# Attention 1 of a four-block transformer: the next pair's queries are made in four groups during the pair before, in a second buffer, and a loop round covers two pairs

## The diff under test

The tiles qhi and qlo get a second buffer in attention 1 (`qbufs`). The four groups of the next pair's queries go from unit 13 to units 5, 7, 9 and 11 (`ask_at`), on TensorE and on VectorE; they are written to the buffer that the current pair doesn't read (`1 - b`). Since the buffer is a constant of the code, the loop's round covers two pairs, and two pairs are written out ahead of the loop instead of one: `Fori(1, ng // 2)`, 7 rounds. The clearing of qhi and qlo at the stage's start covers both buffers. Attention 3 keeps one buffer and its order.

```diff
@@ -1053,7 +1053,10 @@
-            qhi, qlo = (st.sb(n, [CR, slots, width if full else P], F32R) for n in ("qhi", "qlo"))
+            qbufs = 2 if full else 1
+            qhi, qlo = (st.sb(n, [CR, qbufs, slots, width if full else P], F32R) for n in ("qhi", "qlo"))
+            ask_at = {5: 0, 7: 1, 9: 2, 11: 3}
@@ -1092,17 +1095,25 @@
-                for i in range(peel):
+                if full:
+                    for i in range(2):
+                        for u in range(nu):
+                            step(i, u, i)
+                    with eng.Fori(1, ng // 2) as j:
+                        for b in range(2):
+                            for u in range(nu):
+                                step(2 * j + b, u, b)
...
@@ -1174,14 +1185,16 @@
-                    if q == 0 and (not isinstance(i, int) or i > behind):
+                    if q == 0 and full and (not isinstance(i, int) or i > 1):
+                        pe.wait_ge(out_kept, i - 1)
+                    if q == 0 and not full and (not isinstance(i, int) or i > behind):
                         pe.wait_ge(out_kept, i - behind)
...
-                                m = pe.matmul(ps_s[:, k, 0:BK], part[:, h, at], cxt[:, h, w, keys],
+                                m = pe.matmul(ps_s[:, k, 0:BK], part[:, b, h, at], cxt[:, h, w, keys],
...
-                    n = nq * (i + behind + 1)
+                    n = nq * (i + (2 if full else behind + 1))
...
-                    if live(i, u, 0) and u == nu - 1:
+                    if full and live(i, u, 0) and u in ask_at:
+                        queries(i + 1, ask_at[u])
+                    if not full and live(i, u, 0) and u == nu - 1:
                         for q in range(nq):
                             queries(i + 1, q)
...
-                            views = [(qhi[:, :, cols], qlo[:, :, cols], q32[:, 0:hq * tg].rearrange(
+                            views = [(qhi[:, b, :, cols], qlo[:, b, :, cols], q32[:, 0:hq * tg].rearrange(
...
-                    if live(i, u, 0) and u == nu - 1:
-                        queries(i + 1)
+                    if full and live(i, u, 0) and u in ask_at:
+                        queries(i + 1, 1 - b, [ask_at[u]])
+                    if not full and live(i, u, 0) and u == nu - 1:
+                        queries(i + 1, 0, range(nq))
```

More of the change, by code:

```diff
@@ L1093, in steps @@
             def steps(eng, step):
-                for i in range(peel):
-                    for u in range(nu):
[L1097 to L1103, removed]
+                if full:
[6 more added lines that the diff above has]
+                                step(2 * j + b, u, b)
+                else:
+                    for i in range(peel):
+                        for u in range(nu):
+                            step(i, u, 0)
+                    with eng.Fori(peel, ng - 1) as i:
+                        for u in range(nu):
+                            step(i, u, 0)
+                    for u in range(nu):
+                        step(ng - 1, u, 0)
                 for u in range(4):
-                    step(ng, u)
+                    step(ng, u, 0)
             def live(i, u, lag):
@@ L1182, in queries, with scores @@
                     m.then_inc(q_made, 1)
-                def scores(i, u):
+                def scores(i, u, b):
                     v = nu * i + u
@@ L1251, in project, with step @@
                     m.then_inc(projected, 1)
-                def step(i, u):
+                def step(i, u, b):
                     if live(i, u, 0):
-                        scores(i, u)
+                        scores(i, u, b)
                     if live(i, u, 1):
@@ L1276, in _, with queries @@
             def _(dve):
-                def queries(i):
-                    for q in range(nq):
+                def queries(i, b, qs):
+                    for q in qs:
                         n = nq * i + q
@@ L1288, in queries @@
                             cols = slice(q * hq * L, (q + 1) * hq * L)
-                            views = [(qhi[:, :, cols], qlo[:, :, cols], q32[:, 0:hq * tg].rearrange(
+                            views = [(qhi[:, b, :, cols], qlo[:, b, :, cols], q32[:, 0:hq * tg].rearrange(
                                 "p (b c) -> p b c", b=slots))]
                         else:
-                            views = [tuple(x[:, h::2, P // 2 * h:P // 2 * h + L] for x in (qhi, qlo)) +
+                            views = [tuple(x[:, 0, h::2, P // 2 * h:P // 2 * h + L] for x in (qhi, qlo)) +
                                      (q32[:, 0:tg].rearrange("p (b c) -> p b c", b=slots)[:, h::2, :],)
@@ L1351, in _ @@
                 dve.wait_ge(ones_set, 4)
-                queries(0)
+                queries(0, 0, range(nq))
                 if not full:
```

## The program it belongs to

```python
def _L1_xattn_ref(x, context, Wq, Wk, Wv, Wo, bo):
    HEADS = 16
    DIM_HEAD = 64
    SCALE = DIM_HEAD ** (-0.5)
    q = (x @ Wq).reshape(B, N, HEADS, DIM_HEAD).transpose(0, 2, 1, 3)
    k = (context @ Wk).reshape(B, M, HEADS, DIM_HEAD).transpose(0, 2, 1, 3)
    v = (context @ Wv).reshape(B, M, HEADS, DIM_HEAD).transpose(0, 2, 1, 3)
    dots = jnp.einsum('bhnd,bhmd->bhnm', q, k) * SCALE
    attn = jax.nn.softmax(dots, axis=-1)
    out = jnp.einsum('bhnm,bhmd->bhnd', attn, v)
    out = out.transpose(0, 2, 1, 3).reshape(B, N, HEADS * DIM_HEAD)
    return out @ Wo + bo
```

## Where the time went without the edit

| | |
|---|---|
| time, median of 3 runs | 5362.53 us (5360.59 to 5368.59) |
| the profiled execution | 5364.85 us, its span 5363.1 us |
| TensorE busy over the span | 4418.4 us (82%) |
| VectorE busy over the span | 3413.8 us (64%) |
| mean granted TensorE clock | 0.887 of full |
| attention 1's main stage | from about 1374 to 3101 us of the span |

### Profiler output for the unedited kernel

One profiled execution on the slowest core, in us unless ns is written; L12 is line 12 of the kernel. 1 busy time (PEld: TensorE's weight loads), 2 busy tenths in 40 slices (PEclk: granted clock), 3 DMA queues, 4 the chain that ended last, 5 costly groups with the idle time before them and its releaser, 6 DMA issues. The chain is left out here.

```text
span 5363.1 us, 99725 instructions
## 1 busy us (share of the span) xinstructions
PE 4418.4 (82%) x34185; PEld 3753.2 (70%) x34185; DVE 3413.8 (64%) x5857; ACT 2278.9 (42%) x4584; POOL 1442.8 (27%) x1142
## 2 busy tenths in 40 slices
PE   5399999975789998998999838777599999987684
PEld 4277777763688888888888836565477777765573
DVE  4477777766655666566556637876677777765545
ACT  0166556552233333333333315554355656653341
POOL 0233333422110101011001006654433334323320
PEclk6599999987789998999999968887799999988887
DMA  7344444420110001000100020000144444420282
GB/s 237 96 92 107 101 93 107 95 49 9 45 27 21 21 17 26 21 21 17 27 20 21 4 63 0 0 0 1 40 102 102 93 108 100 98 54 24 49 181 55
DMA packets 190536, 314.81 MB, mean 59 GB/s; under 512 B 132372, under 2 KB 140870, under 8 KB 190406
## 3 DMA queue, kind: packets, MB, share of 16 engines
q1 hardware_dynamic: 186822, 294.71, 24.5%
q10 hardware_dynamic: 3584, 18.43, 0.9%
HBM read 146.07 MB, written 19.54 MB: 31 GB/s over the span
## 5 line engine op out<-in xcount | busy, mean ns | idle before, releaser
L1232 PE MATMUL a1m_ps_o<-a1m_cn,a1m_prob_t 125*128 125x97 f32 x5376 | 652.9, 279 | 0.2 <-issue 0.2
L1373 ACT ACTIVATE a1m_prob<-a1m_ps_s,a1m_neg_max 128x500 f32<-128x500 f32 x672 | 405.8, 675 | 557.1 <-DVE a1m_neg_max L1311 557.1
L1232 PEld LDWEIGHTS a1m_ps_o<-a1m_cn,a1m_prob_t 125*128 125x128 f32 x5376 | 640.8, 198 | 0.4 <-issue 0.4
L1308 DVE TENSOR_REDUCE a1m_bank_max<-a1m_ps_s 128x1 f32<-128x500 f32 x672 | 455.4, 678 | 145.6 <-PE a1m_ps_s L1198 144.1
L1162 POOL TENSOR_TENSOR a1m_cxt<-a1m_raw,g_zeros 98x1500 fp32r<-98x1500 f32 x32 | 86.7, 2711 | 1428.5 <-PE a1m_ps_s L1198 1384.9
L1198 PE MATMUL a1m_ps_s<-a1m_cxt,a1m_qhi 98*128 98x500 f32 x1344 | 436.1, 406 | 6.7 <-DVE a1m_qlo L1300 5.0
L818 ACT ACTIVATE a0m_prob_t<-a0m_ring 125x448 f32<-125x448 f32 x768 | 384.2, 546 | 106.0 <-PE a0m_ring L525 104.5
L818 ACT ACTIVATE a2m_prob_t<-a2m_ring 125x448 f32<-125x448 f32 x768 | 384.2, 547 | 105.2 <-PE a2m_ring L525 103.6
L725 DVE TENSOR_REDUCE a2m_bank_max<-a2m_ps_s 112x1 f32<-112x1000 f32 x256 | 302.5, 1182 | 157.4 <-PE a2m_ps_s L574 157.4
L725 DVE TENSOR_REDUCE a0m_bank_max<-a0m_ps_s 112x1 f32<-112x1000 f32 x256 | 302.5, 1182 | 153.9 <-PE a0m_ps_s L574 153.9
L1214 PE MATMUL a1m_ps_t<-g_ident,a1m_prob 128*125 128x128 f32 x2688 | 373.2, 275 | 1.1 <-ACT a1m_prob L1373 0.8
(11 more groups left out here) (787 smaller groups left out, 9926.3 us busy)
## 6 DMA issues: line engine op xcount, KB each, us to landing
a0m_ks<-a0m_k_hi SPq DMA_DIRECT2D x256, 187.5 KB
a2m_ks<-a2m_k_hi SPq DMA_DIRECT2D x256, 187.5 KB
a0m_ks<-a0m_k_lo SPq DMA_DIRECT2D x128, 187.5 KB
a2m_ks<-a2m_k_lo SPq DMA_DIRECT2D x128, 187.5 KB
ctx_t<-cprep_tr ACTq DMA_DIRECT2D x32, 562.5 KB
a0m_raw<-ctx_t SPq DMA_DIRECT2D x32, 562.5 KB
a1m_raw<-ctx_t SPq DMA_DIRECT2D x32, 562.5 KB
a2m_raw<-ctx_t SPq DMA_DIRECT2D x32, 562.5 KB
```

Source lines behind the costliest of these rows:

```text
L1232: m = pe.matmul(ps_o[at, 0:CO], prob_t[:, u % 2, t, at], cn[:, h, t, :], start=(t == 0), stop=(t == KT - 1))
L1308: dve.tensor_reduce(bank_max[:, s, k:k + 1], ps_s[:, k, 0:BK], AX.X, ALU.max).then_inc(bank_maxed, 1)
L1373: act.activation(prob[:, s, k * BK:(k + 1) * BK], ps_s[:, k, 0:BK], ACT.Exp, bias=neg_max[:, s:s + 1]).then_inc(exped, 1)
```

## A guess before measuring

TensorE was taken to bound attention 1's units, with idle waits and a low clock at pair ends. -136.9 - 63.2 + 3.1 + 6 = -191 us from 5364.85, less 2.3 to the runs' median, gave 5172 us; range 5155 to 5215.

## Measured

Faster: a run takes 3.2% less time than it did.

The changed kernel takes **5196.87 us** (median of 4 runs, 5187.81 to 5200.39). Beside it the kernel before took 5365.56 us (4 runs, 5360.59 to 5372.6). The ratio is 0.9682, 95% interval 0.9664 to 0.97: a gain of about 169 us (161 to 180 by the interval), where 191 were forecast. 5172 us was forecast, the range was 5155 to 5215. The profiled execution took 5194.94 us, its span is 5193.2 us.

What follows compares the result with a forecast made beforehand.

Steps and rivals of the forecast that it cites:

- The waits and the clock: Attention 1, pair ends: TensorE's idle before query matmuls goes, 136.9 us, and the low clock after it, 63.2 us.
- The query groups: Attention 1, TensorE: 64 groups at 0.93 us each stay, paid at the boundary before, so no difference.
- The clearing: Attention 1's start: VectorE clears qhi and qlo at twice the size, without cover, adding 3.1 us.
- VectorE's work at nothing: Units with queries: VectorE's three operations per group cost nothing, covered by its wait for the sums.
- The margin of 0.88 us: Units with queries: VectorE has 3.78 us until the reciprocal is released and needs 2.90 us.
- Rival (b): Units with queries: VectorE's work is not hidden, 64 x 1.63 = 104 us, so 5276 us; 7 in 100.
- The jump: Attention 1's loop: a two-pair round is fetched again at 6 jumps back, 1 us each, 6 us in all.
- The sequencer's lead of 2 us: TensorE: its sequencer handled a unit's first instruction 2 us before TensorE reached the scores, so the jump's lower bound is 0.
- the price of a packet: TensorE's instruction queue at a jump: a packet takes about 1.2 us, by the queue's busy share.
- the bound of 2.8: Jump back: upper bound per jump, a whole transfer of 4.8 us less the sequencer's 2 us.
- rival (a): Jump back: costs its upper bound and the clock, 6 x (2.8 + 3.95) = 40 us, so 5206 us; 14 in 100.
- the forecast's own bounds: Total time: 5155 with free jumps, hidden clearing and run spread; 5183 with 2.8 us at each jump.

Runs made afterwards that it cites:

- e1: The changed kernel with all 16 pairs of attention 1 written out, no loop and no jump back; 5156.41 us, ratio 0.9599 to the kernel before.
- e5: The changed kernel with two query groups a unit earlier (units 5 and 7 to 4 and 6); 5205.84 us, ratio 0.9694 to the kernel before.
- e2_four: The changed kernel with a loop round of four pairs instead of two, two taken jumps; 5178.66 us, ratio 0.9636 to the kernel before.
- e3_pad: The changed kernel with 50 more TensorE instructions ahead of the loop, from waits already met; 5174.15 us, ratio 0.964 to the kernel before.

## Afterwards

### Why the prediction was right, and what it mis-sized

**The waits and the clock.** Right. 16.23 us a pair went; over the 15 pair ends inside the stretch that is 243.5 us, less 64 groups of 0.78 = 49.9, which is 193.5. e1, which has only this part, measured 1666.21 - 1471.55 = 194.7.

**The query groups** were to cost 0.93 us each in their new places; they cost 0.78, which is 64 x 0.15 = 10 us better than forecast. The duration of a row was taken where the distance to the next start counts.

**The clearing**: +3.1 forecast. From the first clearing to the first neg_max it is 33.80 us now and 1404.66 - 1374.20 = 30.46 before: +3.3. The first clearing of the kernel before:

```profile
1374.20 1.55 DVE L1347 MEMSET a1m_qhi<- 98x1792 f32 x1 [1.15 <-PEq L70]
```

**VectorE's work at nothing**: right, but its reason was too narrow. The margin of 0.88 us is not what protects the time; e5 breaks it by 2.3 us, about as the prediction said (the reciprocal at 2207.45, 5.99 us behind neg_max, in place of the 3.71 us of an undisturbed group), and loses 1.1 us in the whole stretch. Rival (b), 104 us for a lost margin, could not have come about that way.

**The jump** is the mis-sized term: 6 x 1 = 6 us forecast, 34.8 measured. That the round is not kept and that the gap comes once in two pairs was right, and 15 packets come per round, where about a dozen were forecast. The sequencer's lead of 2 us was right too: the jump shown above began at 2149.2, and TensorE ran out of work at 2151.3. What failed is the price of a packet, "about 1.2 us" worked out from the queue's busy share. That is the packet's transfer alone, 0.96 us at the jump shown. A jump waits some 1.0 us before the transfer and 1.4 behind it too, 3.3 to 3.7 us in all by the sequencer's rows. The 3.34 us of this one, less the lead of 2.1, and 0.4 from its end to the scores make the first gap of 1.65. This still lies inside the bound of 2.8. Outside it lie the second packet, 0.81 us, and the clock, 3.3 us: the path of rival (a), which held 14 in 100 and gave 40 us for the six. The second packet stood in neither the forecast nor a rival. The measured 5197 us is nearer to (a)'s 5206 than to 5172, and above the 5183 that the forecast's own bounds gave; it lies in the range because the range was taken on to (a).

The rule that the prediction cited, the Trainium skill, "Runtime: NRT & Kernel Launch", section "Instruction fetch mechanics", has a taken branch stall when its target has to be fetched. The runs agree: 3.3 to 3.7 us at a jump of the changed kernel, with a packet within it, against 0.2 in the old round without one. The 2048 instructions that the prediction took from it lie between the round that was kept, 1555 rows on TensorE, and the one that was not, 3110.

**The sum**: 16 x 16.23 - 64 x 0.78 = 209.8 off, 34.8 and 3.3 on: -171.7 us, against about 169 measured. Two errors, 10 us too little gain at the groups and 29 us too little loss at the jumps, make 19 of the 22 us that were missing; the rest is less than the interval. The forecast signs came as said, but for the clock, which was to stay at 2.4 GHz through the stage and falls at the six jumps.

### What to carry to other kernels

Before a loop round is made larger, look at how long its jump takes on the sequencer and how many packets the instruction queue moves per round: here a round of some 1550 instructions on TensorE was kept and its jump free, and one of some 3110 was not, at 2 to 6 us a jump on the engine that bounds. If a round has to grow past what is kept, write the loop out or make the jumps few, and try where the jump lands: 50 idle instructions ahead of the loop were worth 15 us here. A short operation that moves into a stream that is full costs the distance between starts, not its row's duration, and an engine that ends late costs only what the bounding engine is made to wait for.

### What the runs showed of the hardware

A jump whose target has to be fetched held TensorE's sequencer for 3.3 to 4.0 us, in rounds of two pairs and of four. At each of these jumps one packet of 16 KB moved within the jump and ended 1.3 to 1.6 us before it, and the next packet started 0.7 to 1.4 us after the jump had ended. In the changed kernel TensorE ran dry before the second packet was there and stood still once more, for up to 0.83 us; in e2_four and e3_pad it did not. VectorE's jumps stayed at 63 ns though its round doubled as well; why was not followed. Idle times of 1.64 to 2.01 us on TensorE were followed by the clock's fall to 1.2 GHz at ten of the twelve jumps of the changed kernel and e3_pad, while both jumps of e2_four, with first gaps of 1.66 and 1.91 us, left it at 2.4 GHz.
